# Pairs moved from the finishing steps into the mlp, gelus ahead of the scaled half, roots ahead of four gather units

### Which function is being tuned?

```python
xn = _layernorm(x)
h   = relu(xn @ W1 + b1) @ W2 + b2
gnn = h + segment_sum(h[dst], src, N)            # 100,000 edges: one gather and one sum each
k, q, v = split(layernorm(xn) @ kqv_w + kqv_b)
y   = v + linear_attention(k, q, v) @ proj_w + proj_b
mix = y + gelu(layernorm(y) @ mlp_w1 + mlp_b1) @ mlp_w2 + mlp_b2
x1  = x + gnn + mix
ll, lh, hl, hh = haar_dwt2(_layernorm(x1))
ll_new = gelu(interp(ll) @ fc1_w.T + fc1_b) @ fc2_w.T + fc2_b
out = x1 + haar_idwt2(ll_new, lh, hl, hh)
```

### Which lines change?

Every turn of the mlp after the first does five and six pairs by turns instead of five, 142 in all instead of 130, so that the finishing steps do 64 instead of 76. GpSimd computes the roots of a finishing step four units of gathers (`BP` = 4) earlier in its program. ScalarE computes the tail gelus of step b ahead of the scaled half of step b + 1.

```diff
-TURN, SECOND, BETWEEN, MLP, JOIN, TAIL_TURN = (6, 14, 16), [14, 10, 9, 8] + [7] * (STEPS - 4), 4, [10] + [5] * (STEPS - 1), 6, 2
+TURN, SECOND, BETWEEN, MLP, JOIN, TAIL_TURN = (6, 14, 16), [14, 10, 9, 8] + [7] * (STEPS - 4), 4, [10] + [5, 6] * (STEPS // 2), 6, 2
...
             for b in range(1, STEPS - 1):
-                gathers(units_before(BEFORE_LAST + sum(LAST[:b])) + RING)
+                gathers(units_before(BEFORE_LAST + sum(LAST[:b])) + RING - BP)
                 roots(steps[b + 1])
             gathers(UNITS)
...
                 scaled_rows(steps[b])
                 if 0 < b and b + 2 < STEPS:
                     copy_accT(steps[b + 2])
+                tail_gelus(steps[b])
                 if b + 1 < STEPS:
                     scaled_half(steps[b + 1])
-                tail_gelus(steps[b])
```

### What does the profiler show before the change?

The page is one execution under the profiler, slowest core; times in us unless marked ns, Lnnn a source line. Parts: engine busy times, 40 slices in busy tenths (PEclk is TensorE's granted clock), DMA queues, the critical chain, the costliest instruction groups (busy, mean ns, idle before and its releaser), DMA issues.

```text
span 1632.8 us, 27397 instructions
## 1 busy us (share of the span) xinstructions
PE 1517.4 (93%) x8967; PEld 1265.3 (77%) x8967; DVE 1124.5 (69%) x2498; ACT 843.8 (52%) x1936; POOL 982.1 (60%) x1057
## 2 busy tenths in 40 slices
PE   4999999999888899999999997999999996888897
PEld 3777888878767788888888886888888884666664
DVE  5898989888435557766666666676666653776676
ACT  2144555555446534444445367665666543666673
POOL 4022444334577767677777777777777773777740
PEclk9999999999889999999999999999999997999998
DMA  7024333332434665566766677788777755776762
GB/s 209 13 64 121 86 93 96 93 96 85 122 103 132 192 177 169 166 176 191 211 180 176 190 226 186 212 235 218 220 209 210 199 158 149 215 208 210 213 179 70
DMA packets 94135, 263.70 MB, mean 162 GB/s; under 512 B 24003, under 2 KB 26051, under 8 KB 93994
## 3 DMA queue, kind: packets, MB, share of 16 engines
q1 hardware_dynamic: 52938, 149.07, 30.9%
q0 software_dynamic: 41056, 112.88, 25.6%
HBM read 210.64 MB, written 44.90 MB: 157 GB/s over the span
## 4 chain that ended last, share of the span: by engine, by line
PE 63%; DVE 12%; POOL 10%; issue 6%; ACT 5%; DMA 3%; SPq 1%; DVEq 0%; POOLq 0%; ACTq 0%
POOL sb_weights L720 6%; DVE sb_weights L1626 4%; PE bank L1036 3%; PE bank L1134 3%; PE bank L1037 3%; PE bank L1038 3%; PE bank L1136 3%; PE bank L1135 3%; PE bank L1123 3%; PE bank L1124 3%; PE bank L1125 3%; PE bank L826 2%; PE bank L828 2%; PE bank L827 2%; PE bank L987 2%
## 5 line engine op out<-in xcount | busy, mean ns | idle before, releaser
L720 POOL DMA_INDIRECT sb_weights<-hidden_rows,sb_weights x830 | 814.2, 981 | 294.7 <-issue 227.6
L1430 ACT ACTIVATE sb_weights<-sb_const,sb_weights 128x125 f16<-128x125 f16 x880 | 266.2, 388 | 44.8 <-PE turn_bank L989 44.6
L1931 DVE TENSOR_TENSOR sb_acc<-sb_acc,bank 125x257 f32 x220 | 92.6, 421 | 180.2 <-PE bank L989 166.9
L1931 DVE TENSOR_TENSOR sb_acc<-sb_acc,turn_bank 125x257 f32 x220 | 92.6, 421 | 149.0 <-PE turn_bank L989 140.2
L1626 DVE TENSOR_TENSOR sb_weights<-sb_weights 128x512 f32<-128x512 f32 (+3 forms) x242 | 158.4, 696 | 3.4
L687 POOL TENSOR_SCALAR sb_const<-sb_const 125x2 f32<-125x2 f32 x25 | 9.4, 378 | 219.8 <-ACT sb_step L1323 219.8
L826 PE MATMUL bank<-sb_w_parts,sb_x_high 128*125 128x512 f32 (+1 forms) x400 | 139.9, 350 | 0.0
L828 PE MATMUL bank<-sb_w_parts,sb_x_low 128*125 128x512 f32 (+1 forms) x400 | 135.8, 339 | 0.0
L827 PE MATMUL bank<-sb_w_parts,sb_x_high 128*125 128x512 f32 (+1 forms) x400 | 135.7, 339 | 0.0
L1434 ACT ACTIVATE sb_weights<-sb_weights,sb_const 128x1000 f16<-128x1000 f16 x110 | 124.2, 1129 | 3.6
L1339 ACT ACTIVATE sb_step<-sb_step 125x256 f32<-125x256 f32 x100 | 47.9, 505 | 141.6 <-DVE sb_step L1797 140.9
(11 more groups left out here) (386 smaller groups left out, 4337.1 us busy)
## 6 DMA issues: line engine op xcount, KB each, us to landing
sb_step<-x_t SPq DMA_DIRECT2D x50, 500.0 KB, 4.2
sb_step<-x SPq DMA_DIRECT2D x51, 448.0 KB
sb_weights<-hidden_rows,sb_weights POOLq DMA_INDIRECT x830, 4.1
y_rows<-sb_step SPq DMA_DIRECT2D x25, 448.0 KB
sb_weights<-x SPq DMA_DIRECT2D x24, 448.0 KB
sb_step<-y_rows SPq DMA_DIRECT2D x17, 448.0 KB
sb_step<-z_rows SPq DMA_DIRECT2D x13, 504.0 KB
sb_weights<-z_rows SPq DMA_DIRECT2D x12, 504.0 KB
```

The source lines that it names most:

```text
L720: pool.indirect_dma_start(out=ring[:, r % RING * 2 + h, 0:HID], out_offset=None, in_=table, in_offset=bass.IndirectOffsetOnAxis(ap=row_of[ ...
L1430: mm = act.activation(hit[q % 2][:, i, :], iota_h[:, :], ACT.Abs, bias=less_lane[:, q * BP + i // 2, i % 2:i % 2 + 1])
L1931: dve.tensor_tensor(dst, dst, (BE, BH)[n % 2][0:P, 0:RW], ALU.add).then_inc(g_add, 1)
```

### How long did it take before?

| | before |
|---|---|
| time, median of 3 | 1635.02 us (1622.25 to 1635.48) |
| profiled execution, its time / span | 1634.67 us / 1632.8 us |
| busy: TensorE, VectorE, GpSimd, ScalarE | 93%, 69%, 60%, 52% |
| attention, mlp, finishing steps begin at about | 500, 985, 1375 us |
| granted TensorE clock, mean | 0.97 |
| chain that ended last | PE 63%, DVE 12%, POOL 10%, issue 6%, ACT 5%, DMA 3% |

### What was expected?

The prediction took TensorE as the limit after the change, in the mlp and the finishing steps. Finish -22 us, mlp +7 us (5.4 for pairs, 2 for waits), sum -15 us: 1620 us, range 1602 to 1638.

### Faster or slower?

Run time went down by 1.4%.

| | before | after |
|---|---|---|
| time, median of 10 runs | 1628.88 us (1622.25 to 1635.48) | 1605.96 us (1602.10 to 1610.72) |
| ratio, 95% interval | | 0.9856, 0.9833 to 0.9879 |
| profiled execution, its time / span | 1634.67 / 1632.8 us | 1599.12 / 1597.3 us |
| TensorE busy | 1517.4 us (93%) | 1503.2 us (94%) |

The change makes the kernel 22.9 us faster, 1.4%.

The account below looks back on a forecast made before the run.

Parts of the forecast that it names:

- where the change acts: Finishing steps: `fc2` waited 22.8 us for gelus, behind scaled half, roots and gathers; earlier roots end that, TensorE becomes the limit.
- the price in the mlp: Mlp, where TensorE is never idle: gains 12 pairs at 0.45 us each, 5.4 us.
- the size of the finishing step: Finish: a step falls from 10.88 to 9.6 us; about 18 steps save 1.25 us each, 22 us.
- the 9.6: Finishing step after the change: 9.35 us TensorE busy, less half a pair, plus some 0.5 us of `fc2` waiting.
- The 10.88 us: Finish before the change: time from one step's roots to the next step's, taken as the step length.
- TensorE's 43 busy us of 50: Finish: TensorE's busy share applied to the step, 10.88 x 43 / 50 = 9.35 us busy.
- the moved half pair: Finishing step: TensorE loses half a pair, a pair being four matmuls of 0.11 us, 0.45 us.
- the idle time: Finish: TensorE's idle 7.0 us of 50 was said to bound the gain, as no TensorE work is removed.
- The 0.5 us that `fc2` should still wait for the gelus: Finishing step after the change: `fc2` still waits some 0.5 us for fc1's gelus.
- the allowance for waits around the mlp: Mlp: 2 us allowed for waits on gathers, beside the 5.4 us for pairs.
- The way to the other side: Mlp: gathers of 1.34 us empty the ring of 12; turns add 24 us, finish returns 12: 1647 us; slower by over 1% 0.08.
- The chances: Whole kernel: faster by over 1% 0.42, within 1% 0.50, slower by over 1% 0.08.

### Why was the prediction right in kind and too small?

**The main cause.** Two limits lay on top of each other in a finishing step, and the change lifts both. One was a loop of 9.6 us: inverse roots on GpSimd, scaled half and behind it the gelus on ScalarE, `fc2` and the W2 products on TensorE, row statistics on VectorE, next roots. The other was GpSimd's own work, 8.4 us in steps with three units of gathers and 10.8 us in steps with four. Before, a step took 10.60 us on average. The gelus in front cut the loop: that edit alone gave 1612.41 us against 1629.42, 17 of the 23 us (12 to 22 by its interval). With them in front, GpSimd was left as the limit, and the pairs moved into the mlp took that away: both together gave 1605.48 us against 1629.52, as fast as the whole change (1605.96 us). TensorE then sets the steps at 8.8 us, idle 0.2 us of 50 instead of 7.0.

**Right: where the change acts.** The prediction had TensorE saturated in the mlp and waiting for the gelus in the finish, behind ScalarE's scaled half and GpSimd's gathers, and TensorE as the limit afterwards. The trace of after shows TensorE idle 0.2 us of 50 in the finish. What is wrong is which edit frees `fc2`; see below.

**Right: the price in the mlp.** Forecast were 12 pairs at 0.45 us, 5.4 us. The mlp took 5.3 us more in all four kernels with the pairs moved, and 0.1 us at most in the others.

**Wrong: the size of the finishing step, which is the mis-sized term.** "About 18 steps save 1.25 us each, 22 us" from 10.88 to 9.6 us. Measured are 10.60 to 8.76 us, 1.84 us a step, 18 x 1.84 = 33 us; the steps around these saved 5 us more. Three things went into the 9.6:
- The 10.88 us was read off a single step with four units. Such a step is the longer kind; the mean was 10.60. TensorE's 43 busy us of 50 had to be put on the mean: 9.11 us, not 9.35.
- Busy time beside a wait isn't all work. `fc2`'s four matmuls stood in the chain with 1.13 us whenever they had waited, and with 0.86 us when they hadn't. That takes 0.27 us off, the moved half pair 0.25: 9.11 - 0.27 - 0.25 = 8.6 us, an estimate 0.15 us under the 8.76 measured. So the idle time didn't bound the gain as the prediction had it: it was 10.60 x 7.02 / 50 = 1.49 us a step, with the half pair 1.74, and 1.84 were saved. Over the whole kernel TensorE's busy time fell from 1517.4 to 1503.2 us in the two traces, though its work stayed the same.
- The 0.5 us that `fc2` should still wait for the gelus didn't come. Between fc1 and `fc2` stand the four matmuls that open the next x1, 1.98 us in the chain, and the two gelus, 0.65 us together, run beside them.

**Too small: the allowance for waits around the mlp.** Two microseconds were allowed. The stretch between the last `mlp2` product and the first `fc2` took 39.2 us on average in the four kernels with the pairs moved and 34.1 us in the four without, 5.1 us more. Two waits of TensorE make up 4.8 of it. Its wait there for the load of the graph sums (L1159) was 6.3, 7.3, 6.4 and 9.0 us with the pairs moved and 1.4, 4.9, 4.4 and 5.0 us without, 3.3 us more on average; its wait for `z_rows` (L1194) was 1.5 us longer on average. Why those loads land later wasn't tried, so this cause stays open.

**What the terms add up to.** -33 + 5.3 + 5.1 = -23 us looks like the measured -22.9, but that it fits so well is partly luck: the 33 us leave out 5 us that the first and the last steps of the finish saved in these two traces. With the whole finish, 242.8 to 204.9 us, the sum is -37.9 + 5.3 + 5.1 = -27.5 us. The traces are of one execution each, that of before above its median and that of after below, and where in the stages these last 5 us of scatter lie isn't known. The finish gave 33 to 38 us in them; 22 was forecast. The prediction started from 1635.02 us, the median of three; over ten runs the kernel before took 1628.88 us, so 6.1 of the 14 us between the forecast 1620 us and the measured 1605.96 us are the starting point's.

**Missing: that there were two limits.** The prediction tells the loop as a consequence of GpSimd's late roots, and expects that fewer gathers, and so earlier roots, open it. They don't. With the pairs moved alone gathers fell from 43.5% to 4.9% of the chain between 1435 and 1552 us, and a step still took 9.57 us: 1625.08 us against 1629.42. The trace of before had shown it: the steps behind its last gather took 9.4 us, with the same waits. With pairs and roots moved it was 9.40 us a step, and 1620.60 against 1629.52.

**Not told apart: the three edits.** The prediction says only that the roots come earlier, not which edit does that or what it is worth. The edit that moves the roots gave nothing alone, a ratio of 0.999 (0.9968 to 1.0012), and without it the other two gave the whole gain. Only where the gelus still stand behind the scaled half did it shorten a step, from 9.57 to 9.40 us. Once they stand in front, later roots are still in time: ScalarE waited 11.4 us for them in 150 us instead of 3.0, and TensorE was still idle only 0.27 us of 50.

**The way to the other side didn't come.** The prediction's rival had gathers of 1.34 us emptying the ring of gathered rows in the mlp, which would have made the kernel slower. In the kernel after, the windows show 79 gathers in 75.94 us, 0.96 + 0.30 = 1.26 us each, 27.7 us for eleven units against 27.9 us of TensorE, and the mlp grew by no more than its pairs. So GpSimd kept up by 0.2 us in two turns; with more pairs in the mlp it might not, which wasn't tried. The 1.34 us came from one window with few gathers, in which half of them took 0.95 us or less and the longest 1.95 us.

**The chances.** 0.50 for within 1% and 0.42 for faster was too cautious by the term above, and that 1605.96 us falls inside the range owes something to its width: the range of 1602 to 1638 us holds 1605.96 us, but near its edge, and the change is clear of 1% (interval 1.2 to 1.7%).

**How busy time misled.** In the kernel with the gelus alone GpSimd's gathers, its roots and the 0.30 us between gathers were the whole chain for 28 us. Between 1500 and 1550 us it was busy 39.53 us, 79%, while TensorE, which didn't set the steps, was busy 46.34 us, 93%. The Trainium skill, Perfetto Trace Analysis, section Identifying the Most-Contended Engine, says to find the limiting engine by the share of time that it executes, and that for GpSimd this share is also a fair measure of how close one is to the roofline. Here the measurement differs: at 79% busy GpSimd had nothing left, because what lies between two gathers isn't counted. In the kernel after it is busy 72 to 76% between 1400 and 1550 us and doesn't set the steps, so a few per cent decide.

### What carries over to other kernels?

Before you price a step, follow the chain from one event to the same event of the next step, over several steps: where the lengths alternate (here 9.6 and 11.1 us), two limits take turns, and each has to be priced with the other lifted. In an in-order program, put the operation that another engine waits for ahead of one that waits for a third engine; here exchanging two calls on ScalarE gave 17 us of 1629. And look at the last steps, in which one of the two limits has run out: they show the other by itself. Size a gain by the busiest engine's work without its waits, from a stretch in which it doesn't wait, and not by busy share times step length.

### What did the runs show that was not expected?

- A pair of groups (four f16 matmuls) costs a saturated TensorE 5.3 / 12 = 0.44 us, though the profile gives each matmul a mean of 277 ns (L987), 1.1 us for four: the profile's duration of such a matmul is 2.5 times what it adds to the time. The Trainium skill, Perfetto Trace Analysis, section Identifying the Most-Contended Engine, says that matmul busy time is not a good measure of how close one is to the roofline, because pipelined matmuls look smaller in the trace. The trace agrees that durations mislead, but here they are larger than what the matmul costs, not smaller.
- GpSimd's gathers of 0.95 us never stood closer than 0.30 us in the chains read: a unit of two costs 2.5 us, and a fourth unit in a step 10.78 - 8.38 = 2.4 us.
- With the work moved from one stage to the next, the stretch between them grew by 5.1 us for 12 pairs, nearly as much as the pairs themselves cost; the waits for two loads make up most of it, and why they land later is open.
